# A graph-attention and mixture-of-experts layer: expert rows and biases added to the output by accumulating DMAs

## The edit

Each tile of x1 is stored to `out` as soon as its normalised rows are made. The scatters go to `out` itself, as indirect DMAs that add to what is there, with the node's row as index. Since two experts can hold the same node, scatter e now waits until scatter e-1 has landed, and the buffer of expert e is written once scatter e-2 has landed. All ten tiles of the bias are computed within the first four experts, in the two banks of layer 4, copied by VectorE over `base`, and added to `out` by accumulating DMAs of five tiles each: one between the scatters 2 and 3, one between 3 and 4 (tile 9, partly filled, goes by a DMA of its own). The reading back, the last sums and the last stores are gone. A path for experts with more than 128 nodes, changed in the same way, is left out here; it isn't taken with these inputs.

```diff
--- before.py
+++ after.py
@@ -17,7 +17,7 @@
 SLOPE = 0.2
 LN_EPS = 1e-5
 WSLOTS = 4
-BIAS1 = 4
+BIAS_TILES = ((0, 2), (2, 5), (5, 8), (8, 10))
 BT = 4
 SLOTS = 16
 APB = 10
@@ -160,9 +160,7 @@
         a1m = carve(aggw, NT * H * D1, [NP], parts=H)
         iota_n = carve(aggw, NT * H * D1 + NP, [NP], F16)
 
-        def bias_bank(t, i):
-
-            return banks[(1 + 2 * (t % 3) + i) % 6][:, 0:F // 2]
+        bias = base
 
         wslot = [aggw[:, NT * H * D1:NT * H * D1 + 16 * HID], ring[:, NT * F:NT * F + 16 * HID],
                  hres[:, 0:16 * HID], aggw[:, 0:16 * HID]]
@@ -176,8 +174,6 @@
         ys = [ring[:, F * (4 + i):F * (5 + i)] for i in range(2)]
         hid = [[ring[:, F * 6 + HID * (3 * i + k):F * 6 + HID * (3 * i + k + 1)]
                 .rearrange("p (c n) -> p c n", c=HC) for i in range(2)] for k in range(3)]
-        YR = 4
-        ypair = [ring[:, 2 * F * i:2 * F * (i + 1)] for i in range(YR)]
 
         mk = carve(sm, 0, [NT, 2, NX])
         lg, ex, rk, gm = [carve(sm, NT * 2 * NX + NT * NX * i, [NT, NX]) for i in range(4)]
...
@@ -304,18 +300,16 @@
              "smallT_ready rden_ready res_done scaled summed x1_ready var2_ready sd2_ready h2_ready "
              "h2_turned h2T_ready logits_done logits_read maxed maxed_index ex_in "
              "ex_lg ex_made ex_ready m_ready rank_done gm_ready gm_turned gmT_ready sl_ready "
-             "slots_done slots_ready bias_done base_ready xg_zeroed xg_turned xgT_a xgT_d "
+             "slots_done slots_ready bias_done bias_read bias_out xg_zeroed xg_turned xgT_a xgT_d "
              "l1_done g1_ready l2_done g2_ready l3_done z_ready l4a_done l4_done ya_ready "
              "yd_ready gathers_begun scatters_begun rank_max_ready rank_all_ready flag3_ready "
-             "ident_ready firsts_copied dd_ready extra_step ex_in_w ex_in_x ex_out sum_ready out_done ones_set").split()]
+             "ident_ready firsts_copied dd_ready extra_step ex_in_w ex_in_x ex_out y_out out_done ones_set").split()]
         x_in = [sem(f"x_in{i}") for i in range(NT)]
         oht_in = [sem(f"oht_in{i}") for i in range(4)]
         g_in = [sem(f"g_in{i}") for i in range(RB)]
         h2_out = [sem(f"h2_out{i}") for i in range(2)]
         w_in = [sem(f"w_in{i}") for i in range(WSLOTS)]
         xg_in = [sem(f"xg_in{i}") for i in range(WSLOTS)]
-        y_out = [sem(f"y_out{i}") for i in range(2)]
-        ypair_in = [sem(f"ypair_in{i}") for i in range(YR)]
 
         W0, WH = 4, 17
         WE = 3 * NE
@@ -409,6 +403,7 @@
             for t in range(NT):
                 sp.wait_ge(h2_ready, t + 1)
                 sp.dma_start(h2_dram[t * P:(t + 1) * P, :], xg[t % 2]).then_inc(h2_out[t % 2], 16)
+                sp.dma_start(out[t * P:t * P + rows(t), :], base[0:rows(t), t, :]).then_inc(out_done, 16)
             sp.wait_ge(res_done, NT)
             load_expert(2, 2)
             sp.wait_ge(x1_ready, NT)
@@ -430,19 +425,8 @@
                                      .rearrange("(p c) m -> p (c m)", p=P)).then_inc(ex_in_w, 16)
                 sp.wait_ge(extra_step, X0 + OT * XK + 1)
 
-            for i in range(2):
-                sp.wait_ge(y_out[i], 16 * (NX // 2))
-            for t in range(NT + YR - 1):
-                if t < NT:
-                    if t >= YR:
-                        sp.wait_ge(sum_ready, t - YR + 1)
-                    sp.dma_start(ypair[t % YR][0:rows(t), :],
-                                 y_dram[2 * t * P:2 * (t * P + rows(t)), :]
-                                 .rearrange("(p k) f -> p (k f)", k=2)).then_inc(ypair_in[t % YR], 16)
-                u = t - (YR - 1)
-                if u >= 0:
-                    sp.wait_ge(sum_ready, u + 1)
-                    sp.dma_start(out[u * P:u * P + rows(u), :], base[0:rows(u), u, :]).then_inc(out_done, 16)
+            sp.wait_ge(y_out, 16 * NX)
+            sp.wait_ge(bias_out, 16 * 3)
             sp.wait_ge(out_done, 16 * NT)
 
 
@@ -491,7 +475,7 @@
                                 first[:, k:k + 1], None, ALU.subtract).then_inc(dd_ready, 1)
 
             token_bound = pool.to_reg(NP - 1)
-            row_bound = pool.to_reg(2 * NP - 1)
+            row_bound = pool.to_reg(N - 1)
 
             pool.wait_ge(flag2_ready, 1)
             with pool.If(pool.value_load(flags[0:1, 1:2]) < 1):
@@ -535,12 +519,26 @@
                                      bounds_check=token_bound, oob_is_err=False).then_inc(xg_in[b], 16)
 
             def scatter(e, b):
-                ch.link(g.tensor_copy(so[b][:, :], at_col(slot_s, e)))
+                ch.link(g.tensor_copy(so[b][:, :], at_col(slot_g, e)))
                 pool.wait_ge(ya_ready, e + 1)
                 pool.wait_ge(yd_ready, e + 1)
+                if not isinstance(e, int) or e > 0:
+
+                    pool.wait_ge(y_out, e * 16)
                 pool.sem_inc(scatters_begun, 1)
-                g.indirect_dma_start(y_dram, bass.IndirectOffsetOnAxis(so[b][:, 0:1], 0), ys[b], None,
-                                     bounds_check=row_bound, oob_is_err=False).then_inc(y_out[b], 16)
+                g.indirect_dma_start(out, bass.IndirectOffsetOnAxis(so[b][:, 0:1], 0), ys[b], None,
+                                     bounds_check=row_bound, oob_is_err=False, compute_op=ALU.add)\
+                    .then_inc(y_out, 16)
+
+            def add_biases(lo, hi):
+
+                pool.wait_ge(bias_read, 2 * hi)
+                pool.sem_inc(scatters_begun, 1)
+                full = min(hi, NT - 1)
+                g.dma_start(out[lo * P:full * P, :].rearrange("(t p) f -> p t f", p=P), bias[:, lo:full, :],
+                            accum_op=ALU.add).then_inc(bias_out, 16)
+                if hi == NT:
+                    g.dma_start(out[full * P:N, :], bias[0:LAST, full, :], accum_op=ALU.add).then_inc(bias_out, 16)
 
             for s in range(WSLOTS):
                 gather(s, s)
@@ -553,8 +551,18 @@
                         pool.wait_ge(xg_turned, e + 1)
                         gather(e + WSLOTS, s)
 
-                    pool.wait_ge(y_out[s % 2], q * 32 + 16 * (s // 2))
+                    if isinstance(e, int) and e == 0:
+                        pool.wait_ge(out_done, 16 * NT)
+                    if isinstance(e, int) and e == 3:
+                        pool.wait_ge(bias_out, 16)
                     scatter(e, s % 2)
+                    if isinstance(e, int) and e == 2:
+                        pool.wait_ge(y_out, 16 * 3)
+                        add_biases(0, NT // 2)
+                    if isinstance(e, int) and e == 3:
+                        pool.wait_ge(y_out, 16 * 4)
+                        add_biases(NT // 2, NT)
+                        pool.wait_ge(bias_out, 16 * 3)
 
             run(pool, NX // WSLOTS, group, ch, 2 * WSLOTS, first=True)
             pool.wait_ge(flag3_ready, 1)
...
@@ -942,16 +949,14 @@
             link(v.tensor_scalar(flag_f[:, 0:1], rank_all[0:1, :], float(P), None, ALU.is_ge))
             v.tensor_copy(flags[0:1, 2:3], flag_f[:, 0:1]).then_inc(flag3_ready, 1)
 
-            def add_biases(ts):
-                for t in ts:
+            def stage_biases(lo, hi):
+                for t in range(lo, hi):
                     dve.wait_ge(bias_done, t + 1)
                     for i in range(2):
-                        v.tensor_tensor(base[:, t, i * F // 2:(i + 1) * F // 2],
-                                        base[:, t, i * F // 2:(i + 1) * F // 2], bias_bank(t, i), ALU.add)\
-                            .then_inc(base_ready, 1)
-
-            add_biases(range(BIAS1))
-
+                        v.tensor_copy(bias[:, t, i * F // 2:(i + 1) * F // 2], banks[4 + i][:, 0:F // 2])\
+                            .then_inc(bias_read, 1)
+
+            dve.wait_ge(out_done, 16 * NT)
 
             def turn(e, b):
                 dve.wait_ge(xg_turned, e + 1)
@@ -963,13 +968,18 @@
                     e, b = q * WSLOTS + s, s % 2
                     if not (last and s == WSLOTS - 1):
                         turn(e + 1, 1 - b)
+                    if isinstance(q, int) and q == 0:
+                        stage_biases(BIAS_TILES[s][0], BIAS_TILES[s][0] + 1)
                     for m in range(HC):
                         dve.wait_ge(l3_done, e * 2 + (m + 1))
                         v.tensor_scalar(hid[2][b][:, m, :], banks[2 + m][:, 0:P], at_col(bT[:, 2, m, :], e),
                                         None, ALU.add).then_inc(z_ready, 1)
+                    if isinstance(q, int) and q == 0:
+                        stage_biases(BIAS_TILES[s][0] + 1, BIAS_TILES[s][1])
                     dve.wait_ge(l4_done, e + 1)
-
-                    dve.wait_ge(y_out[b], q * 32 + 16 * (s // 2))
+                    if not isinstance(e, int) or e > 1:
+
+                        dve.wait_ge(y_out, e * 16 - 16)
                     v.tensor_scalar(ys[b][:, F // 2:F], banks[5][:, 0:F // 2], at_col(slot_v[:, 1, :], e),
                                     None, ALU.mult).then_inc(yd_ready, 1)
 
```

(61 more changed lines are left out.)

## What the kernel has to compute

```python
x = x + gnn(layernorm(x), W_fc, attn_l, attn_r, W_res, src, dst)      # this sum is called x1
xt = layernorm(x)
scores = softmax(xt @ gate_w.T)
topk_w, topk_idx = top_k(scores, 2)
topk_w = topk_w / (topk_w.sum(-1) + 1e-20)
h = gelu(einsum('nd,edh->enh', xt, W1) + b1)                          # 32 experts, 768 -> 256
h = gelu(einsum('enh,ehg->eng', h, W2) + b2)                          # 256 -> 256
z = einsum('enh,ehb->enb', h, W3) + b3                                # 256 -> 256
out_all = einsum('enb,ebo->eno', z, Wl) + bl                          # 256 -> 768
y = (take(out_all, topk_idx) * topk_w).sum(axis=1)
return x + y
```

## Baseline

| | |
|---|---|
| time, median of 3 runs | 703.79 us (703.3 to 704.29) |
| profiled execution: its own time | 702.27 us |
| profiled execution: span | 700.4 us |
| TensorE busy | 595.2 us (85%) |
| VectorE busy | 392.9 us (56%) |
| ScalarE busy | 213.9 us (31%) |
| GpSimd busy | 266.7 us (38%) |
| mean granted TensorE clock | 0.901 |
| HBM read, written | 160.64 MB, 24.45 MB |

### Profiler output for the unedited kernel

How to read it: one execution, slowest core, us unless ns; L and a number is a source line. 1 busy time by engine, 2 the same in 40 slices (tenths; PEclk the granted TensorE clock), 3 DMA queues, 4 the chain that set the end, 5 groups by cost and what they waited for, 6 DMA issues and landing times.

```text
span 700.4 us, 9866 instructions
## 1 busy us (share of the span) xinstructions
PE 595.2 (85%) x3115; PEld 448.7 (64%) x3115; DVE 392.9 (56%) x848; ACT 213.9 (31%) x567; POOL 266.7 (38%) x352
## 2 busy tenths in 40 slices
PE   1861899899999999868839899999999999999830
PEld 1761555455555555568727788888888888888510
DVE  3892887798988999799764222222222222222375
ACT  0543335643443333012120223233323333323100
POOL 2306765677777774180012122223332222331100
PEclk9995799999999999978755799999999999999855
DMA  8856887988898986131350179988989898883178
GB/s 254 333 197 199 310 282 247 364 311 310 304 313 284 316 311 217 64 125 68 114 217 24 50 253 310 323 305 311 319 309 302 318 322 302 315 320 129 62 281 345
DMA packets 46584, 175.77 MB, mean 251 GB/s; under 512 B 10271, under 2 KB 10679, under 8 KB 46035
## 3 DMA queue, kind: packets, MB, share of 16 engines
q1 hardware_dynamic: 26707, 95.90, 38.9%
q0 software_dynamic: 17680, 79.05, 32.3%
q10 hardware_dynamic: 2160, 0.37, 0.3%
HBM read 160.64 MB, written 24.45 MB: 264 GB/s over the span
## 4 chain that ended last, share of the span: by engine, by line
PE 70%; DVE 17%; issue 4%; DMA 3%; ACT 2%; POOL 1%; ACTq 1%; DVEq 1%; SPq 0%; POOLq 0%
PE bank L1357 23%; PE bank L1488 14%; PE bank L1521 12%; PE bank L1495 9%; PE duo L1284 5%; PE bank L1465 3%; DVE ring L735 3%; DVE bns L591 3%; DMA ring<-y 2%; PE bank L1433 2%; PE bank L1452 1%; DVE xs L1064 1%; POOL ring L504 1%; ACT aggw L1169 1%; DVE xs L865 1%
## 5 line engine op out<-in xcount | busy, mean ns | idle before, releaser
L1357 PE MATMUL bank<-ring,ohr 128*128 128x390 f32 x628 | 210.5, 497 | 15.7 <-DVE ring L735 15.7
L504 POOL DMA_INDIRECT ring<-edge_rows,si x157 | 157.1, 1001 | 89.1 <-PE bank L1357 49.8
L1357 PEld LDWEIGHTS bank<-ring,ohr 128*128 128x128 f32 x628 | 120.0, 192 | 102.2 <-issue 18.9
L735 DVE TENSOR_TENSOR ring<-ring,duo 128x780 f32<-128x780 f32 x157 | 147.4, 959 | 0.0
L542 POOL DMA_INDIRECT y<-ring,so x32 | 32.7, 1023 | 172.1 <-DVE ring L973 124.6
L973 DVE TENSOR_SCALAR ring<-bank,slot_v 128x384 f32<-128x384 f32 x32 | 19.8, 618 | 117.0 <-PE bank L1521 117.0
L968 DVE TENSOR_SCALAR ring<-bank,bT 128x128 f32<-128x128 f32 x64 | 22.5, 351 | 83.2 <-PE bank L1495 79.4
L1284 PEld LDWEIGHTS duo<-ident,ring 128*128 128x128 f32 x312 | 49.3, 218 | 19.5 <-DVE ring L600 8.5
L1284 PE MATMUL duo<-ident,ring 128*128 128x128 f32 x312 | 53.5, 313 | 9.3 <-DVE ring L600 7.2
L1223 ACT ACTIVATE ring<-bank,bT 128x128 f32<-128x128 f32 x64 | 23.5, 367 | 101.9 <-PE bank L1488 101.9
L1488 PE MATMUL bank<-ring,aggw 128*128 128x128 f32 x384 | 53.1, 290 | 0.8 <-DVE ring L958 0.8
(11 more groups left out here) (200 smaller groups left out, 762.6 us busy)
## 6 DMA issues: line engine op xcount, KB each, us to landing
aggw<-in_L_ffn_W SPq DMA_DIRECT2D x16, 768.0 KB, 4.6
aggw<-in_L_ffn_Wl SPq DMA_DIRECT2D x16, 768.0 KB, 10.1
aggw<-in_L_ffn_W SPq DMA_DIRECT2D x32, 256.0 KB, 6.1
ring<-y SPq DMA_DIRECT2D x9, 768.0 KB, 7.8
ring<-in_L_ffn_W SPq DMA_DIRECT2D x8, 768.0 KB, 4.5
ring<-in_L_ffn_Wl SPq DMA_DIRECT2D x8, 768.0 KB, 10.0
hres<-in_L_ffn_W SPq DMA_DIRECT2D x8, 768.0 KB, 4.7
hres<-in_L_ffn_Wl SPq DMA_DIRECT2D x8, 768.0 KB, 10.4
```

The source lines that it names most:

```text
L504: g.indirect_dma_start(ring[:, j % SLOTS * FX:(j % SLOTS + 1) * FX], None, h_dram, bass.IndirectOffsetOnAxis(si[:, j:j + 1], 0), bounds_ch ...
L735: v.tensor_tensor(G[:, k, :, 1:DX], G[:, k, :, 1:DX], w.unsqueeze(2).broadcast_to([P, H, D1]), ALU.mult).then_inc(mult_done, 1)
L1357: ins = T.matmul(pair(g, i), ohr[:, j % SLOTS, :], G[:, j % SLOTS, i * HH:(i + 1) * HH, 1:DX], start=(j == GROUPS[g]), stop=(j == GROUPS[g ...
```

## On the chip

Run time went up by 5.6%.

The changed kernel took 744.14 us (median of 4 runs, 741.87 to 747.36), beside 703.54 us for the kernel before: a ratio of 1.056 (95% interval 1.0535 to 1.0593), 40.6 us slower. The profiled execution has a span of 742.9 us, beside 700.4.

What follows compares the result with a forecast made beforehand. The prediction took TensorE to bound the loop over experts, and a chain of bias matmuls, reads of y, sums and stores behind it. Its terms, -36 - 5 + 18 + 13 + 30 = +20, gave 724 us, range 682 to 765.

Steps and rivals of the forecast that it cites:

- the tail: Behind the expert loop: only the last scatter is left, so the end lies near 664 instead of 700.4; minus 36 us.
- the stall by the bias DMAs: In the expert loop: two accumulating bias DMAs between scatters stall it by an estimated 10 to 15 us; plus 13 in the sum.
- The earlier start: Before the expert loop: the first expert no longer starts behind four bias tiles; minus 5 us.
- Bias matmuls and copies in the loop: In the expert loop: 40 bias instructions take 14 us, waits for VectorE's copies some 4; plus 18 us.
- The chain of scatters: In the expert loop: scatters waiting for one another need 8.8 us a link, 0.5 more for adding; 28 links cost plus 30.
- The strongest way to the other side: In the expert loop: the scatter chain hides below TensorE's 8.2 us, giving about 686 us; faster overall got 0.38.

## Afterwards

### Why the prediction was right on the direction and short on the size

The forecast was 724 us, 20 slower; measured were 744.1, 40.6 slower, within the range of 682 to 765, which is 83 us wide. The direction came out for the reason given, that what the change adds inside the loop over experts outweighs the tail that it removes. The size didn't: the stall by the bias DMAs was forecast at 13 us and measured at 34.3.

The main cause of the measured outcome is the bias of the last layer, moved into the first four experts: matmuls, VectorE's copies and, above all, the two accumulating DMAs. With scatters into rows of their own and without order, the kernel took 712.4 us with the bias work and 665.2 without it; so the bias costs 47.2 us, and these two kernels hardly spread. With the scatters adding in order, leaving out all bias work took the kernel from 744.1 to 686.4 us (665 to 697), 57.7 less. The second cause is the order of the adding scatters. With that order gone and the bias kept (whose DMAs then wait for no scatter either), the kernel took 712.4 us, 31.7 less than the changed one; 27 of it came behind scatter 4, where the chain took 210 us instead of 237. With both gone it took 665.2, 40.5 under the kernel before. So the change does win its tail, and pays nearly twice as much for it: 47.2 + 31.7 = 78.9. By the medians the same 78.9 can also be split into 21.2 for order among adding scatters, 23.4 for the bias matmuls and copies, 21.8 for the bytes of the bias DMAs, and 12.5 for the waits between them and the scatters. This split goes over the kernels without the bias DMAs and without any bias work, whose single times spread by 16 and 32 us, so its first three parts are good to about ten us or worse.

- The tail, forecast as 36 us less, gave 32.4. The last scatter needs 8.8 us to the end of the span instead of the 4 to 5 forecast. It lands 5.4 us after its start, where a plain one took 3.1 at the same place before; and the span ends 3.4 us after the landing, which the forecast put at nothing.
- The earlier start, forecast as 5 us less: TensorE's first expert started at 384.98 instead of 389.89, 4.9 earlier, but the first scatter came at 406.5 as before, since two tiles of bias had come in between. With scatters unordered and no bias work it came at 403.1.
- Bias matmuls and copies in the loop, forecast as 18 us, cost 23.4 by the medians. In the changed kernel's trace the ten groups of bias matmuls took 16.4 us instead of 14 (nine of 1.55, one of 2.44), and TensorE waited 6.7 us in all for VectorE's copies, 1.1 after each of the six tiles that stand right before layer 4, instead of some 4. The forecast also left out the clock. In the gap between scatters 0 and 1 the granted clock was 0.81 on average, where the loop before has 1.00. The same eight instructions of layer 4 in expert 0, behind one such tile, and in expert 1, behind two on end, in the changed kernel's timeline:

```profile
401.99 2.85 PE L1521 MATMUL bank<-aggw,ring 128*128 128x384 f32 x8 [1.11 <-DVE xs L956]
...
414.61 2.44 PE L1461 MATMUL bank<-bln,hres 32*128 32x384 f32 x4 [1.11 <-DVE xs L956]
417.09 1.02 DVE L956 COPY xs<-bank 128x384 f32<-128x384 f32 x2 [2.53 <-PE bank L1461]
418.16 4.71 PE L1521 MATMUL bank<-ring 128*128 128x384 f32 x8 [1.11 <-DVE xs L956]
```

  The clock granted in these 4.71 us was 0.60, so for the most part the lower level of 1.2 GHz; in the 2.85 us it was 1.00. Expert 2, also behind two tiles, took 4.54, and expert 3, behind one, 2.85. That is 3.5 us more for layer 4 in all.
- The step that failed most is the stall by the two bias DMAs. "With two buffers they stall the loop by an estimated 10 to 15" was a guess without a row; leaving the DMAs out saved 34.3 us by the medians, and 28.7 between the nearest two executions. The first landed after 19.4 us; the second, in two parts, after 11.0 and 12.1, beside the weight loads. They also share GpSimd's queue with scatters and gathers: with all waits for them taken away the time fell only to 731.6 us, and one scatter issued behind them landed after 19.9 us instead of about 8. The Trainium skill, DMA: Bandwidth & Descriptors, section SWDGE vs HWDGE vs iDMA, says that only one queue is allocated for GpSimd's DMAs, and that each DMA engine takes turns between it and the queues of the other issuers; the 19.9 us agree with the one queue. And while GpSimd waits for a bias DMA it issues no gather. TensorE waited 14.2 us for two gathers, 10.7 of it at once, with its granted clock at 0.66 between scatters 3 and 4.
- The chain of scatters, forecast as 30 us, has about the right size (31.7 with the bias kept; 21.2 without bias work, by medians) but for a reason that didn't hold, so the size was luck. "8.8 us a link even if adding costs nothing" took a landing of 7.9 us, measured where scatters overlap, as fixed. Plain scatters in strict order took 663.5 us in all and 8.15 us a link, no more than unordered ones; they landed in 7.4 us. Adding without order costs nothing either: 665.2 us, though an adding scatter then lands in 9.1. Only where both came together did the chain fall behind TensorE's pace of 8.2 us, and not always. In the profiled execution without bias work, adding scatters in order landed in 8.6 us and a link was (687.3 - 403.7)/31 = 9.15; of the same kernel one execution took 665.4 us, another 697.5. With only the bias DMAs left out, one execution ran at 8.5 us a link with landings near 7.7, and then at 9.5 with 8.2. In the changed kernel the last four links, with no weight loads beside them, took 6.5 us each. This points to the landing of an adding scatter beside the weight loads as what decides, by less than a microsecond. What makes it shorter or longer is not settled. Nor did any run add in order into `y`, or add without order into `out`; an adding scatter landed in 5.1 us at the least in either, which speaks against the destination as the cause but doesn't rule it out.
- The strongest way to the other side, that the chain hides below TensorE's pace and the time is 686 us, assumed the bias DMAs at 5 us. Even with the order of the scatters gone altogether and the bias kept the time was 712.4.

The order can't be dropped where two experts hold the same row. The Trainium skill, DMA: Bandwidth & Descriptors, section Rules for kernel authors, says that an accumulate reads its destination and writes it later, and that another write landing in between is lost. No run here shows it: each unordered run had rows of its own.

### What to carry to other kernels

Work moved off the end into a loop is paid at the loop's rates: here a 41 us tail fell to 9, and a bias that had been added in SBUF on both sides of the loop cost 47 to 58 us inside it. The larger part of that went to its DMAs, which shared a queue with the loop's gathers and scatters and halted the engine that issues them; the rest to matmuls and copies that interrupted TensorE. Before ordering DMAs one behind another, compare landing time plus the start of the next DMA, both taken beside the loop's other traffic, with the pace of the loop; a chain within about a microsecond of it may hold or break. And test order and operation apart: here neither cost anything alone.

### What the runs showed of the hardware

- An indirect DMA that adds takes GpSimd 1.60 us to issue (1,596 ns in the changed kernel), a plain one 1.03. It lands in 5.1 to 5.3 us at the least and in 9.1 at the median of unordered ones beside weight loads, a plain one in 2.9 and 7.9.
- A direct accumulating DMA from SBUF of 1920 KB landed in 19.4 us beside the weight loads, about 101 GB/s of its own bytes (1920 x 1024 / 19.4); without the waits, the three DMAs of 1920, 1536 and 294 KB, partly under way together, took 20.5 to 23.4 us.
- In the kernel without the bias DMAs, an adding scatter that waits for the one before took 6.4 us a link with a DMA share of 0.25 (landings of 5.4) and 8.5 to 9.5 beside weight loads with a share of 0.87 to 0.92 (landings of 7.6 to 8.2).
- Behind two short bias tiles with pauses of about 1.1 us the same eight instructions of layer 4 took 4.71 us at a granted clock of 0.60, instead of 2.85 at 1.00 behind one.
